# A patch-embedding and transformer block: position rows, normalised tiles and score banks taken in another order

## The chip, the core and the metric

One core of a Trainium2 chip runs the whole program. The metric is the device time of one execution in microseconds. The engines work side by side, each through its own queue in order: TensorE (PE, with its weight loads as PEld), VectorE (DVE), ScalarE (ACT), GpSimd (POOL) and SyncE (SP, which issues most DMAs). They wait for one another by semaphores.

## What is computed

64 images of 96x96x3 are cut into 36 patches of 768 pixels. Patches are normalised and multiplied by W, normalised again, and get position rows and a class token: 64 x 37 = 2368 tokens of width 256. Then come an attention block with 16 heads of 16 (rotated queries and keys) and a feed-forward block of width 1024 with ternary weights and 8-bit steps, each behind a layer norm and with a residual.

```python
x = layernorm(patches, ln1_g, ln1_b)
x = einsum('bhwp,pd->bhwd', x, W) + bias
x = layernorm(x, ln2_g, ln2_b)
h = concatenate((cls + cls_pos, x + pe), axis=1)
h = h + attn(layernorm(h), Wqkv, bqkv, Wout, bout)   # q, k rotated; softmax over the 37 tokens of an image
h = h + ffn(layernorm(h), W1, b1, W2, b2)            # bitlinear, gelu, bitlinear
```

## The kernel before

Tokens lie in 19 tiles of 128 rows (NT = 18, the last has 64). Everything is written out by hand: each engine has a function `patch_step(s)` (TensorE also `early_step(s)` for s = 1 to 8), and in step s each works on several tiles at different stages. What an engine does in a step it does in the order written.

The way of tile t: TensorE turns its pixels (`turn_pixels`, L402, six transposes into the one area ps_xT), ScalarE copies them out (`pixels_out`, L992, two buffers xT), TensorE multiplies by W (`patch_product`, L414, twelve passes, two PSUM areas). VectorE scales the product (`y_scale`, L685), takes its statistics (`y_stats` L691, `y_mean` L696, `y_var` L701), GpSimd makes the inverse root and leaves out class rows (L1159, L1172), VectorE centres (`y_centre`, L706). Meanwhile TensorE makes the position rows of the tile (`position_rows`, a product of L393 into ps_pos, which is in PSUM bank 4 and single: the rows of tile t wait for h_ready of tile t-1). `h_first` (L714) joins both to h and counts h_ready; `h_stats` (L720), `h_mean` (L726), `h_var` (L731) follow on VectorE, root and shift on GpSimd (L1159, L1179), `h_normal` (L998) on ScalarE, `turn_h` (L441) on TensorE, `h_out` (L1005) on ScalarE into one of HB = 6 buffers hnT. LAG = 9 steps behind the pixels, `qk_product` (L454 and the rows of L393) and `value_product` (L432) use them. `rotate_cos` and `rotate_sin` (L785, L793) read the product on VectorE, GpSimd adds the halves (`add_rotated`, L1166), TensorE turns the sum (`turn_qk`, L462), ScalarE writes qkT (`qk_out`, L1025, L1027).

The product of query and key of a tile goes to bank 6; from tile 13 on the odd tiles use bank 4, which is free when all position rows have been used. Before that, each product waits for the rotation of the tile before it.

Offsets for queries, keys and outputs are mixed in three one-time steps on VectorE: L840 behind patch_step(5), L739 behind patch_step(6) and again behind patch_step(8).

Attention works on pairs of images: `scores(p)` (L518, four banks), `soften(p)` on VectorE (L851, L855), exponentials on ScalarE, `turn_probs` (L528), `attend` (L551), `normalise` (L862, L865), `turn_out` (L536). The first pairs are mixed with the last patch steps; patch_step(NT+LAG+1) holds the rotation of tile 18 on VectorE, patch_step(NT+LAG+2) its `turn_qk` on TensorE. The helper `war(eng, s, t, behind)` waits until tile t-behind has passed semaphore s; `live(t, n)` leaves out tiles that don't exist.

Of the kernel before, what the change touches and what calls it, by code (L numbers as in the profile page):

```python
# [36 lines left out]
HC = NH // 2  # L37
VROW = 2 * HC * VW
LAG = 9
HB = LAG - 3  # L40
EPS = 1e-5
MAGIC = 12582912.0
QB = 127.0
# [39 lines left out]
def live(t, n):  # L83

    return not isinstance(t, int) or 0 <= t < n
# [13 lines left out]
def vit_block(nc, a, out):  # L99
    with ExitStack() as ctx:  # L100
# [132 lines left out]
        def war(eng, s, t, behind=2):  # L233

            if not isinstance(t, int) or t >= behind:
                eng.wait_ge(S[s], t - behind + 1)
# [21 lines left out]

        def qk_bank(t):

            return 4 if t > NT - LAG + 2 and t % 2 else 6

        def ps_qk(t):
            return ps[:, qk_bank(t), :]
# [100 lines left out]
        def _(pe):  # L365
# [29 lines left out]
            def turn_pixels(t):  # L395
                pe.wait_ge(ld_x[t], 16)
                if t == 0:
                    pe.wait_ge(S["ld_tab"], 16)
                war(pe, "x_evac", t, 1)
                n = rows(t)  # L400
                for k in range(KP):
                    mm = pe.transpose(ps_xT[:, k, 0:n], ximg[0:n, t, 128 * k:128 * k + 128], ident[0:n, 0:n])  # L402
                mm.then_inc(S["x_turned"], 1)

            def patch_product(t):
                pe.wait_ge(S["x_evac"], t + 1)
                war(pe, "y_scaled", t)
                if t == 16:
                    pe.wait_ge(S["w_rc"], 1)
                n, dst = rows(t), ps_y(t % 2)  # L410
                for k in range(KP):
                    if t == 0:
                        pe.wait_ge(S["wg_done"], k + 1)
                    mm = pe.matmul(dst[0:n, :], xT[t % 2][:, k, 0:n], w_in[:, k, :], start=(k == 0),  # L414
                                   stop=(k == KP - 1))
                mm.then_inc(S["y_ready"], 1)

            def position_rows(t):
                if t == 0:
                    pe.wait_ge(S["b_done"], 1)  # L420
                pe.wait_ge(S["hot_done"], max(1, min(t, 16)))
                war(pe, "h_ready", t, 1)
                add_rows(ps_pos[0:rows(t), :], t, PE_ROWS, only=True).then_inc(S["pos_ready"], 1)
# [19 lines left out]

            def qk_product(t):
                pe.wait_ge(S["h_canvas"], t + 1)
                war(pe, "qk_rot", t, 2 if t > NT - LAG + 3 else 1)
                if t == 0:
                    pe.wait_ge(S["ld_qk"], 16)
                    pe.wait_ge(S["b_done"], 2)
                if qk_bank(t) == 4:  # L450
                    pe.wait_ge(S["h_ready"], NT + 1)
                n, dst = rows(t), ps_qk(t)
                for k in range(2):
                    pe.matmul(dst[0:n, :], hnT[t % HB][:, k, 0:n], w_qk[:, k, :], start=(k == 0), stop=False)  # L454
                add_rows(dst[0:n, :], t, QK_ROWS).then_inc(S["qk_ready"], 1)
# [12 lines left out]
                pe.matmul(ps_w, onesf[:, :], wabs[:, :], start=True, stop=True).then_inc(S["w_tot"], 1)  # L468

            def early_step(s):  # L470
                turn_pixels(s)
                patch_product(s - 1)
                if s == 5:
                    out_offset()
                if live(s - 4, NT + 1):
                    turn_h(s - 4)
                if live(s - 2, NT + 1):
                    position_rows(s - 2)

            def patch_step(s):  # L480
                if live(s - LAG - 2, NT + 1):
                    turn_qk(s - LAG - 2)
                if live(s - 1, NT + 1):
                    if s == 15:
                        weight_total()
                    patch_product(s - 1)
                if live(s, NT + 1):
                    turn_pixels(s)
                if live(s - LAG, NT + 1):
                    qk_product(s - LAG)  # L490
                    value_product(s - LAG)
                if live(s - 4, NT + 1):
                    turn_h(s - 4)
                if live(s - 2, NT + 1):
                    position_rows(s - 2)

            pe.wait_ge(S["cset"], 1)
            for i in range(13):
# [75 lines left out]
            pe.wait_ge(S["v_evac"], NT + 1)  # L574
            turn_probs(0, 4)
            turn_probs(0, 5)
            patch_step(NT + LAG + 2)
            scores(2)
            attend(0)
            turn_probs(1, 4)  # L580
            turn_probs(1, 5)
# [69 lines left out]
        def _(v):  # L651
# [151 lines left out]

            def patch_step(s):
                if live(s - 3, NT + 1):
                    h_first(s - 3)
                if live(s - LAG - 1, NT + 1):
                    rotate_cos(s - LAG - 1)
                if live(s - 3, NT + 1):
                    h_stats(s - 3)  # L810
                if live(s - LAG - 1, NT + 1):
                    rotate_sin(s - LAG - 1)
                if live(s - 3, NT + 1):
                    h_mean(s - 3)
                if live(s - 2, NT + 1) and s > 2:
                    y_scale(s - 2)
                if live(s - 3, NT + 1):
                    h_var(s - 3)
                if s == 16:
                    weight_scales()  # L820
                if live(s - 1, NT + 1) and s > 2:
                    pixel_stats(s - 1)
                if live(s - 2, NT + 1) and s > 2:
                    y_stats(s - 2)
                if live(s - 1, NT + 1) and s > 2:
                    pixel_mean(s - 1)
                if live(s - 2, NT + 1) and s > 2:
                    y_mean(s - 2)
                    y_var(s - 2)
                if live(s - 1, NT + 1) and s > 2:  # L830
                    pixel_var(s - 1)
                if live(s - 2, NT + 1):
                    y_centre(s - 2)

            for s in range(2, NT + LAG):
                patch_step(s)
# [38 lines left out]
            v.wait_ge(S["p_zero"], 1)  # L875
            attention_step(0)
            patch_step(NT + LAG)
            patch_step(NT + LAG + 1)
            v.wait_ge(S["qk_rot"], NT + 1)
            v.memset(ps[:, 6, 0:NH * VW], 1.0).then_inc(S["a_init"], 1)  # L880
            attention_step(1)
            attention_step(2)
            v.wait_ge(S["qk_canvas"], NT + 1)
            v.memset(ps[:, 7, 0:NH * VW], 1.0).then_inc(S["a_init"], 1)
# [94 lines left out]
        def _(act):  # L979
            act.dma_start(byp[:], a["by_partition"]).then_inc(S["ld_byp"], 16)  # L980
            act.dma_start(tab[:, 0:pe_o], a["table"][:, 0:pe_o]).then_inc(S["ld_tab"], 16)
            act.wait_ge(S["ld_w1"], 16)
            act.dma_start(offs[:, 0:4 * D], spread_row(a["offsets"][0:4 * D], 4 * D)).then_inc(S["ld_offs"], 16)
            act.dma_start(tab[:, pe_o:FTAB], a["table"][:, pe_o:FTAB]).then_inc(S["ld_pe"], 16)
            act.dma_start(wide[:, 0:D], spread_row(a["rows"][0:D], D)).then_inc(S["ld_g2"], 16)
# [43 lines left out]
                ins.then_inc(S["qk_canvas"], 1)  # L1029

            def patch_step(s):
                if live(s - 5, NT + 1):
                    h_out(s - 5)
                if live(s - LAG - 1, NT + 1):
                    values_out(s - LAG - 1)
                if live(s - 3, NT + 1):
                    h_normal(s - 3)
                if live(s - LAG - 2, NT + 1):
                    qk_out(s - LAG - 2)
                if live(s, NT + 1):  # L1040
                    pixels_out(s)
# [284 lines left out]
```

## Time and profile before

| what | us |
|---|---|
| median of 3 runs | 335.76 |
| lowest, highest | 335.01, 336.09 |
| the profiled execution | 335.01 |
| its span | 333.2 |
| TensorE busy | 304.5 |
| VectorE busy | 254.3 |
| ScalarE busy | 195.0 |
| GpSimd busy | 138.9 |

The span is what the trace covers; 1.8 us of the profiled execution lie around it. In a row of the trace, start and duration come first, then engine, line, operation, output and inputs, and in brackets how long the engine had been idle and what ended that. The stages follow one another: first loads and early tiles to about 46 us, the saturated patch stage to about 120, the last query-key products to about 152, attention on 32 pairs to about 237, the feed-forward block to the end.

### The profile page before, as it was taken

To read this page: it belongs to the slowest core of one execution; us is meant where nothing else is said; L and a number is where in the kernel's file an instruction comes from. 1 tells how busy PE (TensorE), PEld (TensorE's weight loads), DVE (VectorE), ACT (ScalarE), POOL (GpSimd) and SP (SyncE) were. 2 spreads that over 40 slices of the span, in tenths; PEclk is the share of its full clock that TensorE was granted. 3 is DMA by queue.
4 is the path that set the end of the run, shared out by engine and by line. 5 is a ranking of instruction groups with operands and counts; after the bars stand their busy time and mean duration, and the time that the engine had idled before them with its cause. 6 is when DMAs were issued, how large, how long until landed. Compare 5 with 4: busy or idle time off the path is not lost.

```text
span 333.2 us, 9403 instructions
## 1 busy us (share of the span) xinstructions
PE 304.5 (91%) x3575; PEld 232.7 (70%) x3583; DVE 254.3 (76%) x666; ACT 195.0 (59%) x366; POOL 138.9 (42%) x262
## 2 busy tenths in 40 slices
PE   8989899999999977998999999999768999999784
PEld 8877676777777644656877777877645777776552
DVE  1778996677757774356888877887489999999982
ACT  0323433545544335447655666655548999999992
POOL 0356665645654467437900000000065565666520
PEclk9999999999999999999999999999999999999996
DMA  6799560010000100113211121111000001000011
GB/s 227 230 369 401 165 223 17 18 36 17 19 17 17 36 17 17 51 35 79 54 42 44 40 47 45 40 47 29 3 0 0 3 32 34 31 33 31 33 48 55
DMA packets 19307, 22.38 MB, mean 67 GB/s; under 512 B 2304, under 2 KB 15888, under 8 KB 19264
## 3 DMA queue, kind: packets, MB, share of 16 engines
q1 hardware_dynamic: 18544, 20.89, 19.3%
q10 hardware_dynamic: 720, 0.90, 1.0%
q8 instruction: 29, 0.48, 0.6%
q14 instruction: 14, 0.11, 0.1%
HBM read 16.76 MB, written 5.02 MB: 65 GB/s over the span
## 4 chain that ended last, share of the span: by engine, by line
PE 68%; DVE 18%; ACT 8%; issue 4%; POOL 1%; DVEq 0%; ACTq 0%
PE ps L414 15%; PE ps L454 10%; PE ps L528 9%; DVE sc L913 7%; PE ps L551 7%; PE ps L432 5%; DVE ximg L934 4%; PE ps L518 4%; PE ps L402 4%; PE ps L536 3%; ACT ximg L1125 3%; PE ps L462 2%; ACT ximg L1120 2%; PE ps L499 2%; PE ps L393 2%
## 5 line engine op out<-in xcount | busy, mean ns | idle before, releaser
L1159 POOL TENSOR_TENSOR rs<-rs,nhalf 128x1 f32<-128x1 f32 (+1 forms) x76 | 45.4, 597 | 159.2 <-DVE rs L907 101.2
L414 PE MATMUL ps<-w_in,xT 128*128 128x256 f32 (+1 forms) x228 | 52.6, 380 | 0.6 <-ACT xT L992 0.6
L414 PEld LDWEIGHTS ps<-w_in,xT 128*128 128x128 f32 (+1 forms) x228 | 41.2, 187 | 6.5 <-ACT xT L992 0.8
L1077 ACT ACTIVATE ximg<-ps 128x296 f32<-128x296 f32 x64 | 26.6, 418 | 30.0 <-PE ps L528 29.4
L998 ACT ACTIVATE hn<-h,nmr,rs 128x256 f32<-128x256 f32 (+1 forms) x19 | 11.4, 600 | 54.9 <-POOL nmr L1179 54.9
L454 PE MATMUL ps<-w_qk,hnT 128*128 128x512 f32 (+1 forms) x76 | 36.2, 598 | 3.5 <-DVE qb L793 3.5
L528 PE MATMUL ps<-tab,ximg 128*128 128x128 f32 x256 | 34.9, 279 | 0.0
L851 DVE TENSOR_REDUCE ximg<-ps 128x16 f32<-128x592 f32 x32 | 24.7, 772 | 13.3 <-PE ps L518 13.1
L1166 POOL TENSOR_TENSOR qa<-qa,qb 128x512 f32<-128x512 f32 (+1 forms) x19 | 24.1, 1266 | 13.0 <-DVE qb L793 13.0
L528 PEld LDWEIGHTS ps<-tab,ximg 128*128 128x128 f32 x256 | 27.4, 141 | 1.3
L714 DVE SCALAR_TENSOR_TENSOR h<-ymid,rs,ps 128x256 f32<-128x256 f32 (+1 forms) x19 | 9.1, 480 | 24.8 <-PE ps L393 20.4
L551 PE MATMUL ps<-ximg 128*37 128x34 f32 x1024 | 25.4, 202 | 1.7 <-issue 1.1
L551 PEld LDWEIGHTS ps<-ximg 128*37 128x37 f32 x1024 | 22.1, 116 | 6.4 <-issue 2.3
L855 DVE TENSOR_TENSOR ximg<-ps,ximg 128x592 f32<-128x592 f32 x32 | 24.8, 776 | 1.1
L1125 ACT ACTIVATE ximg<-ximg,magic,sc 128x1024 f32<-128x1024 f32 (+1 forms) x19 | 23.6, 1241 | 2.4 <-DVE sc L925 1.8
L934 DVE SCALAR_TENSOR_TENSOR ximg<-ps,sc,wide 128x1024 f32<-128x1024 f32 (+1 forms) x19 | 24.4, 1282 | 0.7 <-PE ps L610 0.7
L610 PE MATMUL ps<-w1t,ximg 128*128 128x512 bf16 (+1 forms) x68 | 18.1, 381 | 7.3 <-ACT ximg L1114 6.9
L913 DVE TENSOR_REDUCE sc<-ximg 128x1 f32<-128x1024 f32 (+1 forms) x19 | 22.9, 1208 | 2.1 <-ACT ximg L1120 1.6
L619 PE MATMUL ps<-tab,ximg 128*128 128x128 f32 (+1 forms) x152 | 19.8, 273 | 5.2 <-ACT ximg L1125 5.2
L785 DVE TENSOR_TENSOR qa<-ps,tab 128x512 f32<-128x512 f32 (+1 forms) x19 | 13.0, 686 | 13.4 <-PE ps L393 13.4
L1082 ACT ACTIVATE ximg<-ximg 128x592 f32<-128x592 f32 x32 | 22.6, 706 | 0.0
L454 PEld LDWEIGHTS ps<-w_qk,hnT 128*128 128x128 f32 (+1 forms) x76 | 12.7, 187 | 13.8 <-issue 13.7
(110 smaller groups left out, 666.6 us busy)
## 6 DMA issues: line engine op xcount, KB each, us to landing
ximg<-in_x SPq DMA_DIRECT2D x18, 384.0 KB, 10.3
ximg<-vsc SPq DMA_DIRECT2D x64, 51.0 KB, 1.9
vsc<-vt SPq DMA_DIRECT2D x18, 136.0 KB, 1.7
out<-ximg SPq DMA_DIRECT2D x18, 128.0 KB, 1.7
ximg<-in_W SPq DMA_DIRECT2D x2, 1024.0 KB, 6.3
qkT<-in_W SPq DMA_DIRECT2D x2, 384.0 KB, 4.8
wide<-in_rows SPq DMA_DIRECT2D x1, 640.0 KB, 10.5
qkT<-in_offsets ACTq DMA_DIRECT2D x1, 512.0 KB, 4.0
```

The lines of the kernel that those rows point to most:

```text
L414: mm = pe.matmul(dst[0:n, :], xT[t % 2][:, k, 0:n], w_in[:, k, :], start=(k == 0), stop=(k == KP - 1))
L454: pe.matmul(dst[0:n, :], hnT[t % HB][:, k, 0:n], w_qk[:, k, :], start=(k == 0), stop=False)
L528: mm = pe.transpose(ps[:, b, 128 * g:128 * g + 128], flat[:, at0:at0 + 128], ident)
L551: mm = pe.matmul(dst.rearrange("p (e c) -> p e c", e=2), pT[p % 2][:, g, i, :], rhs, start=True, stop=True)
L851: v.tensor_reduce(mx[u][:, :].rearrange("p (r h) -> p r h", r=4), ps_s, AX.X, ALU.max).then_inc(S["s_max"], 1)
L855: v.tensor_tensor(pr[u][:, :, 0:TOK].rearrange("p (r h) t -> p r h t", r=4), ps_s, mx[u][:, :].rearrange("p (r h) -> p r h", r=4).unsqueeze(3)
L913: v.tensor_reduce(sc[t % 8][0:n, c:c + 1], src[0:n, :], AX.X, ALU.max, apply_absolute_value=True).then_inc(S[f"{x}_amax"], 1)
L934: v.scalar_tensor_tensor(out=hd[t % 3][0:n, :], in0=ps_f[0:n, :], scalar=sc[t % 8][0:n, 3:4], in1=fb1[0:n, :], op0=ALU.mult, op1=ALU.add). ...
L1077: act.activation(pT[p % 2][:, g0:g0 + 4, :, :], ps_pT(b), ACT.Copy).then_inc(S[f"p_evac{b}"], 1)
L1125: act.activation(hd[t % 3][0:n, :], hd[t % 3][0:n, :], ACT.Identity, bias=magic[0:n, :], scale=sc[t % 8][0:n, 6:7]).then_inc(S["f_rnd"], 1)
L1159: pool.tensor_tensor(rs[u][0:n, i:i + 1], rs[u][0:n, i:i + 1], nhalf[0:n, :], ALU.pow).then_inc(S[done], 1)
L1166: pool.tensor_tensor(qa[u][0:n, :], qa[u][0:n, :], qb[u][0:n, :], ALU.add).then_inc(S["qk_sum"], 1)
```

## The change

Six things are written in another order or with other numbers; no arithmetic is added or removed.

- ScalarE issues the loads of offsets, position table and gamma without waiting for W.
- TensorE's early step does the patch product ahead of the transposes of the next tile, and position rows ahead of `turn_h`. `turn_h` works on tile s-3 in place of s-4. In `patch_step` position rows open the step.
- VectorE ends a step with `h_first` and `h_stats` of tile s-2; `h_mean` and `h_var` of tile s-3 open the next one, with the rotations between and behind them.
- hnT gets a seventh buffer, and ScalarE's `h_out` works on tile s-4.
- Bank 4 serves odd tiles from 11 on; the wait for it is unchanged in effect for them (19 tiles of h_first), and two rotations may be outstanding from tile 11 on.
- At the start of attention TensorE makes scores(2) ahead of patch_step(NT+LAG+2), and VectorE softens pair 1 ahead of patch_step(NT+LAG+1).

```diff
-HB = LAG - 3
+HB = LAG - 2
...
-            return 4 if t > NT - LAG + 2 and t % 2 else 6
+            return 4 if t > NT - LAG + 1 and t % 2 else 6
...
             def qk_product(t):
                 pe.wait_ge(S["h_canvas"], t + 1)
-                war(pe, "qk_rot", t, 2 if t > NT - LAG + 3 else 1)
+                war(pe, "qk_rot", t, 2 if t > NT - LAG + 1 else 1)
...
                 if qk_bank(t) == 4:
-                    pe.wait_ge(S["h_ready"], NT + 1)
+                    pe.wait_ge(S["h_ready"], min(NT + 1, t + LAG - 1))
...
             def early_step(s):
+                patch_product(s - 1)
                 turn_pixels(s)
-                patch_product(s - 1)
                 if s == 5:
                     out_offset()
-                if live(s - 4, NT + 1):
-                    turn_h(s - 4)
                 if live(s - 2, NT + 1):
                     position_rows(s - 2)
+                if live(s - 3, NT + 1):
+                    turn_h(s - 3)
 
             def patch_step(s):
+                if live(s - 2, NT + 1):
+                    position_rows(s - 2)
                 if live(s - LAG - 2, NT + 1):
                     turn_qk(s - LAG - 2)
...
-                if live(s - 4, NT + 1):
-                    turn_h(s - 4)
-                if live(s - 2, NT + 1):
-                    position_rows(s - 2)
+                if live(s - 3, NT + 1):
+                    turn_h(s - 3)
...
             turn_probs(0, 5)
+            scores(2)
             patch_step(NT + LAG + 2)
-            scores(2)
             attend(0)
...
             def patch_step(s):
                 if live(s - 3, NT + 1):
-                    h_first(s - 3)
+                    h_mean(s - 3)
                 if live(s - LAG - 1, NT + 1):
                     rotate_cos(s - LAG - 1)
                 if live(s - 3, NT + 1):
-                    h_stats(s - 3)
+                    h_var(s - 3)
                 if live(s - LAG - 1, NT + 1):
                     rotate_sin(s - LAG - 1)
-                if live(s - 3, NT + 1):
-                    h_mean(s - 3)
                 if live(s - 2, NT + 1) and s > 2:
                     y_scale(s - 2)
-                if live(s - 3, NT + 1):
-                    h_var(s - 3)
...
                 if live(s - 2, NT + 1):
                     y_centre(s - 2)
+                    h_first(s - 2)
+                    h_stats(s - 2)
...
             patch_step(NT + LAG)
+            attention_step(1)
             patch_step(NT + LAG + 1)
             v.wait_ge(S["qk_rot"], NT + 1)
             v.memset(ps[:, 6, 0:NH * VW], 1.0).then_inc(S["a_init"], 1)
-            attention_step(1)
             attention_step(2)
...
-            act.wait_ge(S["ld_w1"], 16)
             act.dma_start(offs[:, 0:4 * D], spread_row(a["offsets"][0:4 * D], 4 * D)).then_inc(S["ld_offs"], 16)
...
-                if live(s - 5, NT + 1):
-                    h_out(s - 5)
+                if live(s - 4, NT + 1):
+                    h_out(s - 4)
```

How TensorE passes from early step 8 to patch_step(9), in the order before. Transposes are L402, the patch product L414, position rows L393 with pos_rows and hot, `turn_h` L441; the digit behind xT and hn is the buffer. The last row but one is patch_product(8).

```order
L402 MATMUL ps<-tab,ximg 128x128 x6
L414 MATMUL ps<-w_in,xT1 128x256 x6
L441 MATMUL ps<-tab,hn0 128x128 x2
L393 MATMUL ps<-pos_rows,hot 128x256
L414 MATMUL ps<-w_in,xT0 128x256 x6
L402 MATMUL ps<-tab,ximg 128x128 x6
```

The same place in the changed kernel; the last row is patch_product(8).

```order
L414 MATMUL ps<-w_in,xT1 128x256 x6
L402 MATMUL ps<-tab,ximg 128x128 x6
L393 MATMUL ps<-pos_rows,hot 128x256
L441 MATMUL ps<-tab,hn1 128x128 x2
L393 MATMUL ps<-pos_rows,hot 128x256
L414 MATMUL ps<-w_in,xT0 128x256 x6
```

The transposes of tile 8 now stand behind patch_product(7), and two groups of position rows, of tiles 6 and 7, stand ahead of patch_product(8).

VectorE about its step 5, before: `y_centre` L706, the one-time step L840, `h_first` L714, `h_stats` L720, `h_mean` L726, `y_scale` L685, `h_var` L731.

```order
L706 SCALAR_TENSOR_TENSOR ymid<-ymid,mv,wide 128x256
L840 TENSOR_TENSOR qkT<-ps,qkT 111x256
L714 SCALAR_TENSOR_TENSOR h<-ymid,rs,ps 128x256
L720 BN_STATS st<-h 128x6
L726 BN_AGGR mv<-st 128x2
L685 SCALAR_TENSOR_TENSOR ymid<-ps,rs,yoff 128x256
L731 TENSOR_SCALAR rs<-mv 128x1
```

The same place in the changed kernel, where L840 of before is L838.

```order
L706 SCALAR_TENSOR_TENSOR ymid<-ymid,mv,wide 128x256
L714 SCALAR_TENSOR_TENSOR h<-ymid,rs,ps 128x256
L720 BN_STATS st<-h 128x6
L838 TENSOR_TENSOR qkT<-ps,qkT 111x256
L726 BN_AGGR mv<-st 128x2
L731 TENSOR_SCALAR rs<-mv 128x1
L685 SCALAR_TENSOR_TENSOR ymid<-ps,rs,yoff 128x256
```

The one-time step has passed from ahead of `h_first` to behind `h_stats`, and `h_var` from behind `y_scale` to ahead of it.

VectorE at the start of attention, before: the rotation of tile 17 (L785, L793), that of tile 18 (the 64 rows), the memset of bank 6, then soften(1) and soften(2).

```order
L785 TENSOR_TENSOR qa<-ps,tab 128x512
L793 TENSOR_TENSOR qb<-ps,tab 128x512
L785 TENSOR_TENSOR qa<-ps,tab 64x512
L793 TENSOR_TENSOR qb<-ps,tab 64x512
L880 MEMSET ps 128x272
L851 TENSOR_REDUCE ximg<-ps 128x16
L855 TENSOR_TENSOR ximg<-ps,ximg 128x16x37
```

The same place in the changed kernel, where L851 and L855 are L849 and L853.

```order
L785 TENSOR_TENSOR qa<-ps,tab 128x512
L793 TENSOR_TENSOR qb<-ps,tab 128x512
L849 TENSOR_REDUCE ximg<-ps 128x16
L853 TENSOR_TENSOR ximg<-ps,ximg 128x16x37
L785 TENSOR_TENSOR qa<-ps,tab 64x512
L793 TENSOR_TENSOR qb<-ps,tab 64x512
L879 MEMSET ps 128x272
```

soften(1) has passed ahead of the rotation of tile 18.

## Rows read from the trace of the kernel before

**Rows 1.** Stretches: PE, PEld, DVE, ACT, POOL busy (count), granted clock, DMA share, GB/s

```profile
46.10:120.20 74.10, 74.10 (x362) 55.17 (x363) 54.28 (x166) 32.60 (x73) 41.87 (x76) 1.00 0.06 22
4.00:6.00 2.00, 2.00 (x11) 2.00 (x11) 0.11 (x1) 0.00 (x0) 0.00 (x0) 1.00 1.09 393
6.00:8.00 2.00, 2.00 (x11) 1.84 (x10) 0.55 (x2) 0.00 (x0) 0.00 (x0) 1.00 0.86 289
```

**Rows 2.** Timeline of the early steps: start, duration, engine, line [idle before, what ended it]

```profile
24.08 0.48 DVE L714 SCALAR_TENSOR_TENSOR h<-ymid,rs,ps 128x256 f32<-128x256 f32 x1 [0.71 <-POOL rs L1172]
...
25.06 0.18 DVE L726 BATCH_NORM_AGGREGATE mv<-st 128x2 f32<-128x6 f32 x1
25.16 0.47 DVE L685 SCALAR_TENSOR_TENSOR ymid<-ps,rs,yoff 128x256 f32<-128x256 f32 x1
...
26.97 0.18 DVE L696 BATCH_NORM_AGGREGATE mv<-st 128x2 f32<-128x6 f32 x1
27.19 0.15 DVE L701 TENSOR_SCALAR rs<-mv 128x1 f32<-128x1 f32 x1
...
28.50 0.48 DVE L714 SCALAR_TENSOR_TENSOR h<-ymid,rs,ps 128x256 f32<-128x256 f32 x1 [0.71 <-POOL rs L1172]
...
32.59 0.43 DVE L840 TENSOR_TENSOR qkT<-ps,qkT 111x256 f32<-111x256 f32 x1 [0.37 <-PE ps L386]
...
36.57 1.01 DVE L739 SCALAR_TENSOR_TENSOR qkT<-qkT,tab 111x768 f32<-111x768 bf16 x1
...
42.09 0.48 DVE L714 SCALAR_TENSOR_TENSOR h<-ymid,rs,ps 128x256 f32<-128x256 f32 x1 [0.71 <-POOL rs L1172]
...
46.09 2.86 PE L414 MATMUL ps<-w_in,xT 128*128 128x256 f32 x12 [0.56 <-ACT xT L992]
```

**Rows 3.** The chain that ended last, in order of time: start, duration, piece

```profile
9.67 0.66 PE ps L402 x6
...
59.55 2.59 PE ps L414 x12
...
66.38 2.59 PE ps L414 x12
```

**Rows 4.** Timeline of the first tile

```profile
7.45 1.02 DVE L665 BATCH_NORM_STATS2 st<-ximg 128x6 f32<-128x384 f32 x2 [3.34 <-DMA ximg<-in_x]
...
10.36 0.81 ACT L992 ACTIVATE xT<-ps 128x768 f32<-128x768 f32 x1 [1.02 <-PE ps L402]
...
19.66 0.48 DVE L714 SCALAR_TENSOR_TENSOR h<-ymid,rs,ps 128x256 f32<-128x256 f32 x1 [0.76 <-PE ps L393]
```

**Rows 5.** Timeline of the late query-key products, tiles 10 to 14

```profile
117.06 1.98 PE L454 MATMUL ps<-w_qk,hnT 128*128 128x512 f32 x4
...
122.74 1.96 PE L454 MATMUL ps<-w_qk,hnT 128*128 128x512 f32 x4 [1.85 <-DVE qb L793]
...
124.30 1.26 POOL L1166 TENSOR_TENSOR qa<-qa,qb 128x512 f32<-128x512 f32 x1
...
126.36 0.47 DVE L714 SCALAR_TENSOR_TENSOR h<-ymid,rs,ps 64x256 f32<-64x256 f32 x1 [2.08 <-POOL rs L1172]
...
128.51 1.96 PE L454 MATMUL ps<-w_qk,hnT 128*128 128x512 f32 x4 [1.70 <-DVE qb L793]
...
130.72 0.69 DVE L785 TENSOR_TENSOR qa<-ps,tab 128x512 f32<-128x512 f32 x1 [2.09 <-PE ps L393]
...
135.69 1.88 PE L454 MATMUL ps<-w_qk,hnT 128*128 128x512 f32 x4
```

**Rows 6.** Timeline of the passage into attention

```profile
153.11 0.71 DVE L851 TENSOR_REDUCE ximg<-ps 128x16 f32<-128x592 f32 x1
...
155.41 0.77 PE L551 MATMUL ps<-ximg 128*37 128x34 f32 x32
...
157.29 0.35 PEld L518 LDWEIGHTS ps<-qkT 32*37 32x37 f32 x32 [0.33 <-issue]
...
158.14 0.39 PE L536 MATMUL ps<-tab,ximg 101*128 101x101 f32 x2 [0.32 <-DVE ximg L865]
```

## What the change was forecast to do

> **What bounds the kernel now.** Read in this order: the table of busy time by stretch, the chain that ended last, then the timelines of the three places that the change touches. From 46.1 to 120.2 us TensorE is busy 74.10 of 74.10 us at a granted clock of 1.00 [rows 1]: nothing that another engine does faster helps there, and whatever TensorE loses before 46 us arrives at the end in full. The same holds from about 160 us on, where the chain stays on TensorE pair by pair. So the change is priced at three points of TensorE's path: when does patch_product(8) start (46.09 before), when do the late query-key products run, when does attention start.
>
> Before 46 us the pace is not TensorE's. VectorE works through one round per tile, and the same step returns 4.42 us later: h_first(1) at 24.08, h_first(2) at 28.50, each behind a 0.71 us wait for GpSimd's y root [rows 2]. TensorE's own round there is patch 2.59 and transposes 0.66 [rows 3] plus small products, an estimate of 3.6 us, so it waits.
>
> **Part 1, the first loads.** ScalarE no longer waits for W before it issues offsets (512 KB), the position table (128 KB) and gamma (128 KB). No instruction is saved: no engine waited for these three. They now share the path with W and x(0). In 4 to 6 us the DMA engines are already full, at 393 GB/s; in 6 to 8 us they moved 289 GB/s [rows 1]. x(0) was there at 7.45, when VectorE began on it, and TensorE turns it at 9.67 on the chain [rows 3, 4]; it has about 2.1 us to spare. 0.79 MB ahead of it cost 2.0 us at 393 GB/s and 2.7 us at 289. So the cover is just used up: 0 to +0.7 us, I take +0.3.
>
> The Trainium skill (page Trainium Kernel Development and Optimization, Key Constraints) says that DMAs from the SP, ACT and POOL queues run on the same 16 engines and interleave, so that a second queue saves only issue time. By that rule the term is the one above, by a queue with bandwidth of its own it would be 0 and the sum 338.7. The full share of 4 to 6 us speaks for the rule.
>
> **Part 2, the early steps (s = 1 to 9).** Three things move.
>
> (a) Patch product now goes ahead of the transposes of the next tile, in each step. Before, xT(s) was evacuated while patch_product(s-1) ran. Now patch_product(s) comes directly behind the evacuation of the transposes just made. The evacuation takes 0.81 us on ScalarE [rows 4]. patch(0) starts where turn(1) stood, so 12.9 to 15.5; turn(1) to 16.2; evacuation to 17.0; patch(1) 17.1 to 19.8; turn(2) to 20.5; and only then the position rows of tile 0. h_first(0), which waited for them at 19.66 [rows 4], runs at 20.8: +1.1 us.
>
> (b) VectorE's round gets no shorter. Its cyclic order is the same, h_first, h_stats, h_mean, y_scale and so on; the step is only cut elsewhere, and the wait for the y root stays between y_centre and h_first. One link gets longer: h_var now follows h_mean directly. y_scale came 0.10 behind h_mean (25.06, 25.16) where a dependent step comes 0.22 behind its source (26.97, 27.19) [rows 2]. The round is 4.42 + 0.12, say 4.55.
>
> (c) The two one-time steps L840 (0.43 us) and L739 (1.01 us) stood between y_centre and h_first, inside the wait for GpSimd [rows 2]. They now stand behind h_stats, where nothing is waited for. About 0.2 us of each overlaps the statistics before it, so +0.2 and +0.8; bounds 0 and 1.44 for both together.
>
> The sum of rounds: h_first(0) 20.8, (1) 25.3, (2) 29.9, (3) 34.5, (4) 34.5 + 4.55 + 0.2 = 39.3, (5) 39.3 + 4.55 + 0.8 = 44.6 against 42.09 before [rows 2], (6) 49.2.
>
> What waits for it: before, patch(8) started 4.0 us behind h_first(5), at 46.09, because ScalarE evacuates xT(8) behind h_normal(5) [rows 2]. Now position_rows(7) opens step 9 ahead of patch(8), in one PSUM area, so it must wait for h_first(6): 49.2 + 0.48 + small = 49.8, patch(8) at 49.9. That is +3.8 us. Behind it is TensorE's saturated stretch, which gives nothing back; there VectorE's round of 4.55 plus two rotations of 0.69 [rows 5] is under 6 us, below TensorE's step of 6.8 (59.55 to 66.38 [rows 3]), so the new place of the rotations is free. Bounds of part 2: +1.1, if the round turned out not to decide, and +4.5, if the one-time steps cost their full length.
>
> **Part 3, the late products.** Before, qk(11) and qk(12) waited 1.85 and 1.70 us for the rotation that frees their only bank [rows 5]. Now bank 4 serves from tile 11 on, but this bank held the position rows, so qk(11) waits for h_first(18). The chain to it, in the times of before: qk(10) starts 117.06, VectorE begins its rotation 2.2 us behind such a start (128.51, 130.72), now without h_first in front: 119.3, done at 120.6. GpSimd adds the rotated halves at 121.0, behind the root and shift of tile 17. From that addition to h_first(18) it is 2.06 us (124.30 to 126.36) and 0.47 more [rows 5]. qk(11) starts at 123.7, 1.0 us later than the 122.74 of before. qk(12) then waits for nothing: its other bank was freed by the rotation of tile 10. Before, qk(14) came 12.95 us behind qk(11) (122.74, 135.69 [rows 5]). Of these some 1.9 go with the second wait and its refill, and some 0.6 with the h transposes of tile 16 and the position rows of tile 18, which the new order has done by then. 10.4 are left: 134.1 against 135.69, -1.6 us. Bounds: -3.5 (both waits gone) and 0.
>
> **Part 4, the passage into attention.** On VectorE soften(1) now stands ahead of the rotation of tile 18. It can't start before scores(1) are there, about 153.0 in the times of before (it ran at 153.11 [rows 6]), so the rotation that ran in that gap is pushed behind it. Two passes of 0.71 end at 154.4; two rotations of 0.69 at 155.7; the addition of 1.26 at 157.1; then the transposes. TensorE's order holds attend(0) behind these transposes: 157.5 against 155.41, +2.1. scores(2) are moved ahead, which fills 0.5 us of the wait and is not late any more. Before, TensorE idled 0.33 ahead of scores(3) and 0.32 ahead of turn_out(0) [rows 6]; these two are swallowed. Left: +1.5. Bounds 0 and +2.1.
>
> **The sum.** The profiled execution took 335.01 us, its span 333.2. 0.3 + 3.8 - 1.6 + 1.5 = +4.0, so 339.0. The median of before is 335.76, 0.75 above the profiled one; I put half of that on top: 339.4 us.
>
> **The rivals.**
> GpSimd no longer waited for (faster). If VectorE finds the y root ready when it comes to h_first, its round is 4.55 - 0.71 = 3.8 us. Then TensorE's own early round decides: 2.59 + 0.66 + an evacuation of 0.81 with its hand-overs, an estimate of 4.3 us, patch(8) at 17.1 + 7 x 4.3 = 47.2, +1.1 us. At tile 18 the same shortens the chain to h_first, and qk(11) waits no more: -3.5 in part 3. 335.0 + 0.3 + 1.1 - 3.5 + 1.5 = 334.4, and 332.9 where the passage is free. The deciding point is position_rows(7): it must find h_first(6) done by 47. For it: nothing else holds VectorE there. Against it: root and y_centre stand in the same order as before, with the 0.71 us between them.
> Nearly even. The round stays 4.42 and the one-time steps fit beside GpSimd, so that patch(8) is 2.5 late; the passage is free because scores(1) come early: 335.0 + 2.5 - 1.6 = 335.9.
> The change does not act where it says. If early TensorE still waits as before and only part 4 bites, 335.0 + 1.5 = 336.5. Against it: the order of the instructions does change in every early step.
> More loss. x(0) is 0.7 late, the one-time steps cost 1.4, qk(11) waits for a busy GpSimd so that nothing of part 3 is won: 335.0 + 0.7 + 4.4 + 1.5 = 341.6.
>
> **Chances.** Forecast (337.5 to 340.8) 0.60; GpSimd not waited for 0.10; nearly even 0.12; not acting 0.06; more loss 0.12. About 0.3%, 1.0 us, is what a measurement of this kernel can tell from no change. Faster than 334.8: 0.10. Within: most of nearly even and half of not acting, 0.14. Slower: 0.76. The range leaves out the faster case and the upper part of more loss: 335.8 to 341.6.
>
> **What would show it.** Right: a wait of TensorE of about 0.7 us ahead of each early patch product, h_first(0) near 20.8, rounds of 4.5 us, patch(8) near 50; one wait of about 3 us ahead of qk(11) and none ahead of qk(12); a wait of about 2 us at the transposes of tile 18. Wrong: patch(8) before 48, or no wait at qk(11), or attend(0) following scores(2) at once.

## The result and the profile after

The changed kernel takes 344.01 us (342.73 to 344.87), the kernel before on the same chip 335.38: a ratio of 1.0253, interval 1.0213 to 1.0294. That is slower, as forecast, but by 8.6 us where 4.0 was forecast, and beyond the range's upper end. The profiled execution took 343.08 us.

The page of the changed kernel, its first line, TensorE's busy time and the granted clock in 40 slices:

```profile
span 341.3 us, 9410 instructions
...
PE 310.8 (91%) x3583; PEld 235.1 (69%) x3583; DVE 254.7 (75%) x666; ACT 197.1 (58%) x366; POOL 139.6 (41%) x262
...
PEclk9999997999999997999799999999999999999999
```

The work is the same, yet PE is busy 6.3 us longer than before (304.5, in a trace that lacks 8 of the matmul records), and the clock has three dips. The profile of before had none until its last slice. The stretches, with the columns of [rows 1] (the granted clock stands behind the five engines):

```profile
6.00:8.00 2.00, 2.00 (x10) 1.83 (x10) 0.00 (x0) 0.00 (x0) 0.00 (x0) 1.00 1.04 391
56.00:126.00 70.00, 70.00 (x341) 51.69 (x340) 50.02 (x155) 33.00 (x71) 38.60 (x67) 1.00 0.06 21
48.00:50.00 2.00, 0.44 (x2) 0.20 (x2) 1.25 (x7) 1.13 (x3) 1.27 (x3) 1.00 0.87 288
50.00:52.00 2.00, 1.64 (x7) 1.31 (x8) 1.93 (x6) 0.00 (x0) 0.80 (x3) 0.90 0.04 8
52.00:54.00 2.00, 2.00 (x6) 1.61 (x5) 1.97 (x9) 0.60 (x1) 0.80 (x2) 0.50 0.00 0
54.00:56.00 2.00, 2.00 (x10) 1.48 (x9) 1.25 (x4) 0.17 (x1) 1.90 (x4) 0.74 0.00 0
...
128.00:130.00 2.00, 0.00 (x0) 0.00 (x0) 1.26 (x4) 0.86 (x3) 1.92 (x5) 1.00 0.20 70
130.00:132.00 2.00, 1.95 (x3) 0.95 (x4) 0.53 (x2) 0.00 (x0) 0.67 (x2) 0.53 0.00 0
...
164.00:166.00 2.00, 2.00 (x38) 1.93 (x37) 0.81 (x3) 0.85 (x4) 1.91 (x2) 0.56 0.05 10
```

The saturated stretch is as full as in [rows 1]. But ahead of patch_product(8) TensorE had 0.44 us of work in 2.00, ahead of qk(11) none in 2.00, and then the clock was granted at about half (0.50 and 0.53 in these rows, 0.56 from 164 to 166 us), which is the lower of its two levels, 1.2 and 2.4 GHz, while TensorE was fully busy again.

The early steps, against [rows 2 to 4]: start, duration, engine and line. Lines up to L714 are those of before; L989 is L992 there, and L1169 is L1172.

```profile
8.66 1.02 DVE L665 BATCH_NORM_STATS2 st<-ximg 128x6 f32<-128x384 f32 x2 [4.75 <-DMA ximg<-in_x]
...
17.14 2.86 PE L414 MATMUL ps<-w_in,xT 128*128 128x256 f32 x12 [0.90 <-ACT xT L989]
...
20.90 0.48 DVE L714 SCALAR_TENSOR_TENSOR h<-ymid,rs,ps 128x256 f32<-128x256 f32 x1 [1.62 <-PE ps L393]
...
25.48 0.48 DVE L714 SCALAR_TENSOR_TENSOR h<-ymid,rs,ps 128x256 f32<-128x256 f32 x1 [0.71 <-POOL rs L1169]
...
39.77 0.48 DVE L714 SCALAR_TENSOR_TENSOR h<-ymid,rs,ps 128x256 f32<-128x256 f32 x1 [0.71 <-POOL rs L1169]
...
45.15 0.48 DVE L714 SCALAR_TENSOR_TENSOR h<-ymid,rs,ps 128x256 f32<-128x256 f32 x1 [0.71 <-POOL rs L1169]
...
49.73 0.48 DVE L714 SCALAR_TENSOR_TENSOR h<-ymid,rs,ps 128x256 f32<-128x256 f32 x1 [0.71 <-POOL rs L1169]
...
50.36 0.27 PE L393 MATMUL ps<-pos_rows,hot 111*128 111x256 bf16 x1 [1.71 <-DVE h L714]
50.62 4.49 PE L414 MATMUL ps<-w_in,xT 128*128 128x256 f32 x12
```

Pixels are there at 8.66 in place of 7.45, but the patch product of tile 1 still starts at 17.14, as forecast. h_first runs at 20.90 and 25.48, a round of 4.58, at 45.15 (tile 5) and at 49.73 (tile 6), where 20.8, 25.3, 44.6 and 49.2 were forecast. The position rows of tile 7 wait 1.71 us for it. Then comes what was not forecast: the twelve passes of patch_product(8), 2.86 us in [rows 2], take 4.49.

The late products and the passage into attention on TensorE, against [rows 5, 6]:

```profile
126.69 0.66 PE L462 MATMUL ps<-tab,qa 128*128 128x128 f32 x4
130.05 3.65 PE L454 MATMUL ps<-w_qk,hnT 128*128 128x512 f32 x4 [2.70 <-DVE h L714]
...
135.27 1.88 PE L454 MATMUL ps<-w_qk,hnT 128*128 128x512 f32 x4
...
142.17 1.88 PE L454 MATMUL ps<-w_qk,hnT 128*128 128x512 f32 x4
...
163.49 0.46 PE L462 MATMUL ps<-tab,qa 64*128 64x64 f32 x4 [1.93 <-POOL qa L1163]
163.88 0.97 PE L551 MATMUL ps<-ximg 128*37 128x34 f32 x32
164.78 1.97 PE L528 MATMUL ps<-tab,ximg 128*128 128x128 f32 x8
...
167.81 0.77 PE L551 MATMUL ps<-ximg 128*37 128x34 f32 x32
```

qk(11) waits 2.70 us for h_first(18), qk(12) at 135.27 for nothing, the transposes of tile 18 wait 1.93 us. These are the forecast waits. Behind two of them the same thing happens: qk(11) takes 3.65 us in place of 1.96, the eight transposes of probabilities (L528) 1.97, where the pairs behind them take 1.09.

The last passes of TensorE, as the chain that ended last has them, before and then after:

```profile
327.29 3.03 PE ps L627 x16
```

```profile
336.41 1.99 PE ps L627 x16
```

So the three longer waits of the forecast are there; ahead of the early patch products TensorE waited 0.26 to 0.90 us (about 0.7 forecast), though not at all ahead of patch_product(5). And there is a term that the forecast didn't have. The three slow groups are 0.9 to 1.7 us too long, 4.2 us together, where 4.6 are missing. The kernel before pays such a term once itself: its last 16 passes, behind a wait of 1.96 us and eight transposes, take 3.03 us, here 1.99. Theory: the clock falls behind a long wait. Rivals: these groups are slow through something that runs beside them, or the terms themselves were too small.

### The profile page after: what moved, and what is told of

The parts are those of the page before. It is cut to its first block, busy times and chain, and to the rows that moved or that the text cites. A ratio compares the mean times of both kernels' runs of the same rounds, so it can differ in the third digit from the quotient of the medians.

```text
span 341.3 us, 9410 instructions
## 1 busy us (share of the span) xinstructions
PE 310.8 (91%) x3583; PEld 235.1 (69%) x3583; DVE 254.7 (75%) x666; ACT 197.1 (58%) x366; POOL 139.6 (41%) x262
## 4 chain that ended last, share of the span: by engine, by line
PE 65%; DVE 20%; ACT 7%; issue 4%; POOL 2%; DVEq 0%
PE ps L414 13%; PE ps L454 10%; PE ps L528 9%; PE ps L551 7%; DVE sc L911 7%; PE ps L432 5%; PE ps L518 4%; DVE ximg L932 4%; PE ps L402 3%; PE ps L536 3%; ACT ximg L1122 3%; PE ps L462 2%; ACT ximg L1117 2%; PE ps L393 2%; PE ps L499 2%
## 5 line engine op out<-in xcount | busy, mean ns | idle before, releaser
L1156 POOL TENSOR_TENSOR rs<-rs,nhalf 128x1 f32<-128x1 f32 (+1 forms) x76 | 46.2, 607 | 164.4 <-DVE rs L905 100.8
L414 PE MATMUL ps<-w_in,xT 128*128 128x256 f32 (+1 forms) x228 | 54.8, 391 | 3.6 <-ACT xT L989 3.6
L414 PEld LDWEIGHTS ps<-w_in,xT 128*128 128x128 f32 (+1 forms) x228 | 42.2, 191 | 11.3 <-ACT xT L989 5.1
L454 PE MATMUL ps<-w_qk,hnT 128*128 128x512 f32 (+1 forms) x76 | 37.8, 621 | 2.7 <-DVE h L714 2.7
L849 DVE TENSOR_REDUCE ximg<-ps 128x16 f32<-128x592 f32 x32 | 24.7, 773 | 17.3 <-PE ps L518 17.2
L528 PE MATMUL ps<-tab,ximg 128*128 128x128 f32 x256 | 35.8, 284 | 0.0
L989 ACT ACTIVATE xT<-ps 128x768 f32<-128x768 f32 (+1 forms) x19 | 15.1, 793 | 32.7 <-PE ps L402 32.7
L785 DVE TENSOR_TENSOR qa<-ps,tab 128x512 f32<-128x512 f32 (+1 forms) x19 | 13.1, 691 | 26.3 <-PE ps L393 26.3
L528 PEld LDWEIGHTS ps<-tab,ximg 128*128 128x128 f32 x256 | 28.2, 143 | 1.3
L551 PE MATMUL ps<-ximg 128*37 128x34 f32 x1024 | 25.5, 202 | 1.6 <-issue 1.0
L551 PEld LDWEIGHTS ps<-ximg 128*37 128x37 f32 x1024 | 22.2, 117 | 6.2 <-issue 2.2
L853 DVE TENSOR_TENSOR ximg<-ps,ximg 128x592 f32<-128x592 f32 x32 | 24.8, 776 | 1.1
L610 PE MATMUL ps<-w1t,ximg 128*128 128x512 bf16 (+1 forms) x76 | 19.7, 382 | 5.7 <-ACT ximg L1111 5.6
L1002 ACT ACTIVATE hnT<-ps 128x256 f32<-128x256 f32 (+1 forms) x19 | 7.1, 375 | 30.4 <-PE ps L441 30.4
L619 PE MATMUL ps<-tab,ximg 128*128 128x128 f32 (+1 forms) x152 | 19.8, 273 | 5.2 <-ACT ximg L1122 5.2
L665 DVE BATCH_NORM_STATS2 st<-ximg 128x6 f32<-128x384 f32 (+1 forms) x38 | 19.2, 546 | 4.7 <-DMA ximg<-in_x 4.7
```

The costliest lines, as they stand in the source:

```text
L528: mm = pe.transpose(ps[:, b, 128 * g:128 * g + 128], flat[:, at0:at0 + 128], ident)
L551: mm = pe.matmul(dst.rearrange("p (e c) -> p e c", e=2), pT[p % 2][:, g, i, :], rhs, start=True, stop=True)
L849: v.tensor_reduce(mx[u][:, :].rearrange("p (r h) -> p r h", r=4), ps_s, AX.X, ALU.max).then_inc(S["s_max"], 1)
L853: v.tensor_tensor(pr[u][:, :, 0:TOK].rearrange("p (r h) t -> p r h t", r=4), ps_s, mx[u][:, :].rearrange("p (r h) -> p r h", r=4).unsqueeze(3)
L1156: pool.tensor_tensor(rs[u][0:n, i:i + 1], rs[u][0:n, i:i + 1], nhalf[0:n, :], ALU.pow).then_inc(S[done], 1)
```

## The experiments

**The waits filled.** Products of ones, whose result nobody reads, keep TensorE busy during the three waits; the real work starts no earlier for them. They stand ahead of position_rows(7), ahead of qk_product(11), and in turn_qk(18) ahead of its wait for the sum. This was run on two chips.

```diff
+            def keep_busy(n, bank):
+                for i in range(n):
+                    pe.matmul(ps[:, bank, 0:128], onesf[:, :], onesf[:, :], start=True, stop=True)
...
+                if s == LAG:
+                    keep_busy(3, 7)
...
+                    if s == 20:
+                        keep_busy(5, 0)
...
+                if t == NT:
+                    keep_busy(4, 7)
```

> The changed kernel, with products of ones that nobody reads laid into the three long waits of TensorE: 3 ahead of the position rows of tile 7, 5 ahead of qk_product(11), 4 ahead of the transposes of tile 18. By the first 13 such products (26 passes in 5.91 us) one takes about 0.45 us, so they fill 1.4 of 1.71 us, 2.3 of 2.70 and 1.8 of 1.93, and delay nothing. Theory (after each wait the granted clock falls to half, and that is what the forecast lacked): the clock stays at 1.00, patch_product(8) takes 2.6 to 2.9 us in place of 4.49, qk(11) 1.96 in place of 3.65, the probabilities of pair 1 1.1 in place of 1.97; 344.0 - 1.6 - 1.7 - 1.1 = 339.6 us. Rival (these passes are slow because of something else that runs at the same time, or the loss is spread over the kernel): 343.5 to 344.5 us, with the durations of the changed kernel.

> The kernel with the three waits of TensorE filled by products of ones, again, beside the next one on one chip. Ratio to before 1.008 as measured first (1.005 to 1.011) by the theory of the clock; a ratio above 1.015 would put the first result down to the chip.

Measured: 339.49 us, ratio 1.0082 (1.0051 to 1.0114), and on the second chip 339.41, ratio 1.0094 (1.0063 to 1.0126). TensorE in the second (L459 are the products of ones; L468, L528, L538 and L561 are L462, L518, L528 and L551 of the changed kernel, L724 is its L714):

```profile
47.73 0.83 PE L459 MATMUL ps<-onesf 128*128 128x128 f32 x6
49.61 0.27 PE L393 MATMUL ps<-pos_rows,hot 111*128 111x256 bf16 x1 [1.04 <-DVE h L724]
49.73 2.83 PE L414 MATMUL ps<-w_in,xT 128*128 128x256 f32 x12
...
127.47 1.96 PE L454 MATMUL ps<-w_qk,hnT 128*128 128x512 f32 x4 [1.59 <-DVE h L724]
...
154.46 0.49 PE L528 MATMUL ps<-qkT 32*37 32x74 f32 x32
...
159.22 0.46 PE L468 MATMUL ps<-tab,qa 64*128 64x64 f32 x4 [0.85 <-POOL qa L1173]
159.61 0.77 PE L561 MATMUL ps<-ximg 128*37 128x34 f32 x32
160.31 1.09 PE L538 MATMUL ps<-tab,ximg 128*128 128x128 f32 x8
...
162.11 0.77 PE L561 MATMUL ps<-ximg 128*37 128x34 f32 x32
```

The work behind the waits takes its normal time (2.83, 1.96, 1.09), and the mean granted clock of this execution is 1.00. The products of ones were shorter than expected (0.83, 1.28 and 1.16 us) and left waits of 1.04, 1.59 and 0.85 us; the clock stayed up all the same. Nothing that ran beside the three groups has been moved, so the rival of a busy neighbour falls. The price of the clock is 1.0253 - 1.0094 = 1.6% of 335.4, or 5.3 us by the ratios, 4.6 by the medians (344.01 - 339.41). What is left, a ratio of 1.0094, is 3.2 us (2.1 to 4.2), and on the first chip 2.8 (1.7 to 3.8): the forecast's +4.0 lies inside the one interval and just outside the other. These are differences to a kernel that also runs below full clock in most executions (mean granted clock 0.987 to 1.00). Among the executions of both kernels at 1.00 the filled kernel is 4.9 us slower on the first chip (medians 338.6 and 333.7) and 3.0 on the second (337.5 and 334.5), and the forecast's 4.0 lies between.

**The same kernel again,** beside the next experiments.

> The changed kernel again, unedited, on the chip and in the rounds of the next three, so that they can be set against it. Theory (half clock behind a long wait falls on some executions and not on others; each of the three waits, of 1.7, 2.7 and 1.9 us, is long enough): ratio to before 1.020 to 1.029, the executions spread over about 4 us, with mean granted clocks between 0.98 and 1.00. Rival (the loss is fixed work): all executions within 1 us of each other.

Measured: 343.52 us (342.35 to 344.82), ratio 1.025 (1.0206 to 1.0294). The spread is 2.5 us, less than expected, and no execution is free of dips: their mean granted clocks are 0.978 to 0.985. The clock by slices of the profiled execution, and TensorE at step 9 and in the passage (scores(1), attend(1)):

```profile
PEclk9999999999999998999899999999999999999996
```

```profile
49.72 0.27 PE L393 MATMUL ps<-pos_rows,hot 111*128 111x256 bf16 x1 [1.71 <-DVE h L714]
49.85 2.83 PE L414 MATMUL ps<-w_in,xT 128*128 128x256 f32 x12
...
156.27 0.49 PE L518 MATMUL ps<-qkT 32*37 32x74 f32 x32
...
165.35 0.77 PE L551 MATMUL ps<-ximg 128*37 128x34 f32 x32
```

The same wait of 1.71 us, and no dip behind it: patch_product(8) takes 2.83 us. Here the dips stand at 128, at 162 and in the last slice. Which wait is followed by half clock differs between executions of one kernel; the comparison of 4.49 and 2.83 prices one such dip at 1.66 us in one and the same kernel.

**Part 1 alone,** on the kernel before.

```diff
-            act.wait_ge(S["ld_w1"], 16)
```

> The kernel before with part 1 alone: ScalarE issues offsets, position table and gamma without waiting for W. By the trace of the changed kernel, where x(0) came 1.2 us later but the first transposes only 0.07: +0.1 us, 335.5. By the forecast's term +0.3: 335.7; its bounds are 0 and +0.7. A rival that gives this part the missing 4 us would show about 339.

Measured: ratio 0.9972 (0.9942 to 1.0002). No loss: VectorE sees the pixels later (8.93 in this trace, 7.45 in [rows 4]), but patch_product(8) starts no later (45.60 here, 46.09 in [rows 2]). The order of TensorE is that of before, and its late products say more about the clock:

```profile
122.24 1.96 PE L454 MATMUL ps<-w_qk,hnT 128*128 128x512 f32 x4 [1.85 <-DVE qb L793]
...
128.01 3.23 PE L454 MATMUL ps<-w_qk,hnT 128*128 128x512 f32 x4 [1.70 <-DVE qb L793]
```

The waits are those of [rows 5], 1.85 and 1.70 us. In the profile of before, neither was followed by a dip; here the second was.

**Without part 3** (bank 4 from tile 13 on), once on the changed kernel and once with the waits filled.

```diff
-            return 4 if t > NT - LAG + 1 and t % 2 else 6
+            return 4 if t > NT - LAG + 2 and t % 2 else 6
...
-                war(pe, "qk_rot", t, 2 if t > NT - LAG + 1 else 1)
+                war(pe, "qk_rot", t, 2 if t > NT - LAG + 3 else 1)
```

> The changed kernel without part 3: bank 4 serves from tile 13 on, as in the kernel before, so qk(11) and qk(12) wait for the rotation that frees bank 6 again, about 1.8 us each. Theory: those two waits left the clock at 1.00 in the kernel before and do so here; part 3 was worth about -1.4 in waits but paid 1.7 for the clock, so that it is worth nothing: 343.5 to 344.5 us, no stretch of half clock near 130 us. Rival (part 3 wins 1.6 us as forecast, and the surplus is lost elsewhere): 345.6 us.

> The same without part 3 (bank 4 from tile 13 on); 3 products of ones ahead of qk_product(12) in place of 5 ahead of qk_product(11). It prices the bank edit with the clock kept up. Theory (with the new order of VectorE the rotation of tile 10 is done in time, so without the bank edit qk(11) has no wait and qk(12) one of 1.16 us, against one of 2.70 with it): 1.6 us less than the kernel above. The forecast's own account (part 3 gains 1.6): 1.6 us more than it.

Measured: ratio 1.01 (1.0057 to 1.0143), so 5 us less than the changed kernel, each set against the kernel before on its own chip (3.2 by the traces, 1.5 of waits and 1.7 of clock; the rest lies within the intervals), where no difference was expected. With the waits filled it is 337.82 against 339.41 us beside it: 1.6 less by the medians, as expected, 0.8 by the ratios (1.0069, 1.0039 to 1.0099), and the intervals overlap. In the two traces, both at a mean clock of 1.00, qk(14) starts at 137.89 and at 136.30, 1.6 apart, but at the end only 0.5 of that is left (337.38 and 336.84). So the bank edit costs 1.6 us at the late products; that all of it arrives at the end is not shown. TensorE of the first:

```profile
124.56 1.88 PE L454 MATMUL ps<-w_qk,hnT 128*128 128x512 f32 x4
...
129.34 1.95 PE L454 MATMUL ps<-w_qk,hnT 128*128 128x512 f32 x4 [1.16 <-DVE qb L793]
```

My expectation for the first was wrong: with VectorE's new order the waits of 1.85 and 1.70 us don't come back. The rotation of tile 10 no longer has h_first ahead of it, so qk(11) finds its bank free and qk(12) waits 1.16 us. The bank edit puts 2.70 us in their place, with half clock behind it.

**Without part 4.**

```diff
-            scores(2)
             patch_step(NT + LAG + 2)
+            scores(2)
...
-            attention_step(1)
             patch_step(NT + LAG + 1)
...
+            attention_step(1)
             attention_step(2)
```

> The changed kernel without part 4: scores(2) behind the last patch step, soften(1) behind the rotation of tile 18, as before. Theory (2.0 us of wait and about 0.9 to 1.1 us of half clock behind it): 344.0 - 3.0 = 341.0 us, no stretch of half clock near 165 us. Forecast's own price of part 4, 1.5 us: 342.5. Rival (the passage is hidden anyway): 344.0.

Measured: ratio 1.0138 (1.01 to 1.0177), 1.1% or 3.8 us less than the changed kernel, each set against the kernel before on its own chip (3.0 expected, and the intervals are wide). From scores(1) to attend(1) this takes 6.21 us:

```profile
156.10 0.49 PE L518 MATMUL ps<-qkT 32*37 32x74 f32 x32
...
162.31 0.77 PE L551 MATMUL ps<-ximg 128*37 128x34 f32 x32
```

In the kernel with filled waits it is 154.46 to 162.11, 7.65, so part 4 costs 1.4 us at full clock; in the unedited kernel's second trace 156.27 to 165.35, 9.08, so the clock makes it 2.9.

**Part 2 in two pieces.** Position rows behind the pixels of a patch step; and, apart from that, the early order of before with the one-time steps ahead of h_first.

```diff
             def patch_step(s):
-                if live(s - 2, NT + 1):
-                    position_rows(s - 2)
...
                     turn_pixels(s)
+                if live(s - 2, NT + 1):
+                    position_rows(s - 2)
```

> The changed kernel with the position rows of a patch step behind the transposes of pixels, in place of at its head; patch_product(8) then has no wait for h_first(6) ahead of it. Theory: the wait of 1.71 us is gone and patch_product(8) comes 1.8 us earlier than in the changed kernel, with the half clock behind it gone too: 1.8 to 3.4 us less than the changed kernel. Rival (the pace there is VectorE's, whatever TensorE's order): the same start of patch_product(9), no gain.

```diff
             def early_step(s):
-                patch_product(s - 1)
                 turn_pixels(s)
+                patch_product(s - 1)
...
                     y_centre(s - 2)
+                if s == 5:
+                    v.wait_ge(S["ld_rows"], 16)
...
                     h_first(s - 2)
```

> The changed kernel with the transposes of the next tile ahead of the patch product in the early steps, and the three one-time steps of VectorE ahead of h_first, both as in the kernel before. By the terms of the forecast (1.1 for the order, 1.0 for the one-time steps) patch_product(8) starts 2.1 us earlier and still waits about 1.7 us for h_first(6): 2.1 us less than the changed kernel. Rival (the one-time steps only move the loss, the order of the early step does nothing): under 1 us less.

Measured: ratios 1.0149 (1.0092 to 1.0206) and 1.0173 (1.0124 to 1.0221), beside 1.025 of the unedited kernel: 3.4 and 2.6 us less, with intervals of some 2 us. patch_product(8) in the one trace and in the other:

```profile
48.49 2.86 PE L414 MATMUL ps<-w_in,xT 128*128 128x256 f32 x12 [0.26 <-ACT xT L989]
```

```profile
48.00 0.27 PE L393 MATMUL ps<-pos_rows,hot 111*128 111x256 bf16 x1 [2.01 <-DVE h L714]
48.27 2.83 PE L414 MATMUL ps<-w_in,xT 128*128 128x256 f32 x12
```

Against 49.85 these are 1.4 and 1.6 us. The place of the position rows is a cost of its own: without it patch_product(8) doesn't wait for VectorE's round. The early order and the one-time steps are worth 1.6, not 2.1, since two one-time steps keep some 0.6 us of their price in their old place too (the rounds with them take 4.88 there, against 4.58). The wait of 2.01 us in the second trace is longer than 1.71, and no half clock follows it.

**A better version.** VectorE's order, the h transposes one step earlier and the seven buffers stay; the early order, the one-time steps, the place of the position rows and the passage go back. It was run with the products of tiles 11 and 13 in bank 1, which the pixels have left; with the banks of before; and with bank 1 and TensorE's last wait filled.

```diff
-            return 4 if t > NT - LAG + 1 and t % 2 else 6
+            return 6 if t <= NT - LAG + 1 or t % 2 == 0 else 1 if t < 15 else 4
```

> The new order of VectorE and of the h transposes with seven buffers kept, the rest put back: early order of before, one-time steps ahead of h_first, position rows behind the pixels, no swap in the passage; and the products of tiles 11 and 13 in bank 1, which the pixels have left by then, in place of bank 4, which waits for the last position rows. Theory: neither qk(11) nor qk(12) waits (1.85 and 1.70 us in the kernel before), so 3 to 4 us less than before, ratio 0.988 to 0.992. Rival (the new order itself costs in the steady stretch, or the products then wait elsewhere): ratio 1.000 or above.

> The version with bank 1, but with the banks of the kernel before (bank 4 from tile 13 on): what is left of the change is the order of VectorE, the h transposes one step earlier with seven buffers, and the loads. It tells how much of that version's gain is the order and how much the bank. Theory: qk(11) waits for nothing, qk(12) 1.2 us, with half clock behind it on some executions: 1.2 to 2.5 us more than with bank 1, ratio to before 0.993 to 0.998. Rival (the order itself brings nothing, bank 1 everything): ratio 1.000 and waits of 1.85 and 1.70 us as before.

```diff
+                if t == NT:
+                    keep_busy(6, 1)
```

> The version with bank 1, and 6 products of ones in the last wait of TensorE (ahead of the transposes of the last hidden tile, 1.96 us in the kernel before). Theory: the last 16 passes of L627 take 2.0 us in place of 3.1 where the clock had fallen; by the mean clocks of the executions it falls there in most of them, so 0.5 to 1.0 us less than that version: ratio to before 0.986 to 0.988. Rival (the end waits for ScalarE and VectorE): no change, 0.990.

Measured: with bank 1 331.92 us, 0.9897 (0.9854 to 0.9939); with the old banks 331.68, 0.9889 (0.9859 to 0.9918); with bank 1 and the filled end 330.69, 0.9845 (0.9815 to 0.9874). Bank 1 takes the wait ahead of qk(12) away (124.75, with the old banks 125.72 behind 1.11 us), but no gain from it can be measured. With bank 1 and the filled end it is 1.0 us less than with the old banks, on one chip, though the intervals overlap. The products of ones at the end stand in `turn_hidden` of the last tile, ahead of its wait. The last products with the old banks, and then with the filled end (L625 and L633 are L619 and L627):

```profile
324.71 3.66 PE L627 MATMUL ps<-w2t,ximg 128*128 128x256 bf16 x16
```

```profile
323.99 0.71 PE L625 MATMUL ps<-tab,ximg 64*128 64x64 f32 x8 [0.62 <-ACT ximg L1129]
324.63 2.04 PE L633 MATMUL ps<-w2t,ximg 128*128 128x256 bf16 x16
```

The change thus held a gain of about 1% in what the version with the old banks keeps of it (VectorE's order, the earlier h transposes, the seventh buffer, the loads), and its other parts turned that into a loss of 2.5%. Which of these four brings the gain was not taken apart.

## Why the forecast was right and where it was wrong

- **What bounds the kernel:** right as far as the traces show it. patch_product(9) starts 6.2 us late, and the span grows by 8.1. Before and after:

```profile
52.58 2.75 PE L414 MATMUL ps<-w_in,xT 128*128 128x256 f32 x12
```

```profile
58.76 2.75 PE L414 MATMUL ps<-w_in,xT 128*128 128x256 f32 x12
```

- **Part 1:** +0.3 forecast, no loss measured alone. The pixels did come later: the DMA engines moved 391 GB/s from 6 to 8 us, 289 in [rows 1], and VectorE had them at 8.66 in place of 7.45, 1.2 us later where the working had 2.0 to 2.7. With this the rule that the forecast took from the Trainium skill (page Trainium Kernel Development and Optimization, Key Constraints), that all queues share the engines, agrees. The time that x(0) had to spare covered the delay: TensorE's first transposes began only 0.07 us later.
- **Part 2:** the round of 4.58 (4.55 forecast), the one-time steps (0.2 and 0.8 in the rounds from tile 3 to 4 and 4 to 5) and the start of patch_product(8), +4.5 us against 4.1 for parts 1 and 2, are close to what was worked out. In the other traces with that order the start is 49.7 to 49.9, +3.7. One link was missing: h_first(3) came 4.94 behind h_first(2), as its position rows now stand behind the product of L386, which adds 0.4. And the bound of +4.5 doesn't follow from its terms: 3.8 with 1.44 in place of 1.0 for the one-time steps is 4.2.
- **Part 3:** the net of -1.6 holds at full clock: qk(14) came 6.5 us late (142.17 against 135.69 in [rows 5]), 6.2 of which were there at patch_product(9); without the 1.7 us of the slow qk(11) that is -1.4. But the account was wrong. The gain comes with VectorE's order and the earlier h transposes, which shorten the waits by themselves (none and 1.16 us, where it was 1.85 and 1.70); the bank edit, to which I credited it, takes 1.6 us of it back at qk(14).
- **Part 4:** the wait of 1.93 us and, at full clock, +1.4 us against +1.5.
- **The step that failed:** the price of the work behind each wait. In parts 2, 3 and 4 every group behind a new wait was priced by a row taken at a granted clock of 1.00 ("patch 2.59", qk from 117.06 or 135.69, the pairs of [rows 6]). patch_product(8) measured 4.49 in place of 2.86, qk(11) 3.65 in place of 1.96, the passage 2.9 in place of 1.5. No rival held this either: "more loss" summed larger waits at the same speed. The forecast had foreseen the three waits and asked only when the work behind each would start, not how fast it would run: three dips, some 4.8 us with the whole passage counted.

The Trainium skill (page TensorE: Matmul & The Clock Gate, Part 1: The HAM clock gate) says that TensorE's clock passes at half rate depending on how busy the engine has recently been. The granted clock of 0.50 at 52 to 54 us behind 0.44 us of work in 2.00 agrees with that.

It stays open what decides whether a wait is followed by half clock. In the traces kept, the wait of 2.70 to 2.85 us ahead of qk(11) is followed by it in five of five, that of 1.93 or 1.94 in the passage in five of five, that of 1.96 ahead of the last passes in nine of thirteen, that of 1.71 at step 9 in one of four, and the one of 2.01 there, in one trace, is not. So the length of the wait alone doesn't decide it; what else does was not tested. The intervals of the single parts don't add up to the whole with less than about 2 us of doubt.

## What to carry to other kernels

A new wait on an otherwise saturated TensorE can cost twice: its length, and the work behind it at half clock, here 1.0 to 1.7 us each. One profile without dips is one draw; the clock of another execution, or the same wait in another trace, can show them. Where the wait can't be avoided, products that nobody reads are cheap cover; better is an order in which TensorE doesn't come to wait for another engine's round, as in the versions at 0.989.

## What the hardware showed that was not expected

- Waits of 1.70 to 2.70 us were followed by a granted clock of about 0.5 although TensorE was busy without a break from then on; one wait of 1.71 and one of 1.70 us were followed by it in one trace and not in another, and a wait of 2.01 us was not followed by it.
- With 0.83 us of work laid into the wait of step 9, and 1.04 or 1.05 us of it left, the clock stayed at 1.00 in all three traces.
- 0.79 MB of loads put ahead of the pixels delayed them by 1.2 us, and no cost was measured at the end (ratio 0.9972, 0.9942 to 1.0002).
